# xn and xr turned by VectorE in 32x32 blocks and moved by 16 transfers each

**Trace summary.** The page is one execution under the profiler, slowest core; times in us unless marked ns, Lnnn a source line. Parts: engine busy times, 40 slices in busy tenths (PEclk is TensorE's granted clock), DMA queues, the critical chain, the costliest instruction groups (busy, mean ns, idle before and its releaser), DMA issues.

```text
span 1033.3 us, 24458 instructions
## 1 busy us (share of the span) xinstructions
PE 856.9 (83%) x9197; PEld 367.1 (36%) x9197; DVE 806.4 (78%) x1489; ACT 757.6 (73%) x1043; POOL 649.7 (63%) x1217
## 2 busy tenths in 40 slices
PE   3347888899998989998999989899989998888844
PEld 1102333343433334343434333343434343333322
DVE  2478988979797979889797979798897969794321
ACT  2204777888888888888888888888888887878742
POOL 5412547577766667676777666676767767455752
PEclk9998999999999999999999999999999999999976
DMA  3345343425134251525152342516251423300000
GB/s 99 83 96 87 84 84 84 84 56 108 47 96 82 64 114 54 109 69 94 54 108 49 98 81 63 114 54 115 63 93 53 94 55 79 49 13 23 23 4 17
DMA packets 100646, 74.92 MB, mean 73 GB/s; under 512 B 8488, under 2 KB 100392, under 8 KB 100520
## 3 DMA queue, kind: packets, MB, share of 16 engines
q1 hardware_dynamic: 100528, 73.36, 32.5%
HBM read 39.19 MB, written 34.08 MB: 71 GB/s over the span
## 4 chain that ended last, share of the span: by engine, by line
PE 59%; ACT 18%; issue 11%; DVE 5%; POOL 4%; DMA 2%; SPq 1%; POOLq 0%; ACTq 0%; DVEq 0%
PE sums L380 12%; ACT probs L591 11%; PE ring L341 10%; PE ring L355 8%; PE misc L439 6%; PE ring L365 6%; PE sums L389 5%; PE sums L384 4%; ACT xr L513 2%; DVE neg_max L682 2%; ACT a_out L513 2%; PE misc L417 2%; PE misc L412 2%; PE misc L423 1%; PE misc L451 1%
## 5 line engine op out<-in xcount | busy, mean ns | idle before, releaser
L682 DVE TENSOR_REDUCE neg_max<-ring 128x2 f32<-128x1024 f32 x512 | 619.0, 1216 | 117.1 <-PE ring L355 110.7
L591 ACT ACTIVATE probs<-ring 128x1024 f32<-128x1024 f32 x512 | 512.2, 1022 | 150.0 <-PE ring L341 146.0
L877 POOL TENSOR_SCALAR_AFFINE_SELECT diag<-probs 128x256 f32<-128x256 f32 x512 | 209.5, 410 | 285.9 <-ACT probs L591 263.9
L355 PE MATMUL ring<-k_rows,q_rows 48*128 48x512 bf16 x1024 | 202.1, 393 | 86.3 <-ACT probs L591 70.1
L341 PE MATMUL ring<-q_rows,k_rows 50*128 50x512 bf16 x1024 | 199.1, 387 | 7.8 <-DVE neg_max L682 6.5
L380 PE MATMUL sums<-probs,v_one 128*32 128x512 f32 (+3 forms) x2048 | 192.4, 448 | 0.6 <-DVE sums_t L734 0.3
L389 PE MATMUL sums<-probs,v_one 128*32 128x128 f32 (+2 forms) x1536 | 118.3, 380 | 0.0
L355 PEld LDWEIGHTS ring<-k_rows,q_rows 48*128 48x128 bf16 x1024 | 50.1, 95 | 155.3 <-ACT probs L591 115.5
L384 PE MATMUL sums<-diag,v_only 128*32 128x128 f32 x2048 | 103.4, 274 | 1.3 <-POOL diag L877 1.3
L341 PEld LDWEIGHTS ring<-q_rows,k_rows 50*128 50x128 bf16 x1024 | 49.1, 93 | 154.6 <-issue 104.0
L384 PEld LDWEIGHTS sums<-diag,v_only 128*32 128x32 f32 x2048 | 65.3, 110 | 77.1 <-issue 45.3
(11 more groups left out here) (116 smaller groups left out, 1016.4 us busy)
## 6 DMA issues: line engine op xcount, KB each, us to landing
part_dram<-parts SPq DMA_DIRECT2D x192, 128.0 KB, 2.4
q_rows<-part_dram SPq DMA_DIRECT2D x32, 384.0 KB, 5.9
k_rows<-part_dram SPq DMA_DIRECT2D x32, 384.0 KB, 10.0
x_in<-in_L_attn_embedded_dram SPq DMA_DIRECT2D x16, 256.0 KB, 3.1
xn_dram<-xn SPq DMA_DIRECT2D x16, 256.0 KB, 2.4
xn_res<-xn_dram SPq DMA_DIRECT2D x16, 256.0 KB, 2.9
x_res<-in_L_attn_embedded_dram SPq DMA_DIRECT2D x16, 256.0 KB, 2.9
out_dram<-o_sb SPq DMA_DIRECT2D x16, 256.0 KB, 2.3
```

The lines of the kernel that those rows point to most:

```text
L355: last = nc.tensor.matmul(ring_of("max", b, u)[:, hp, :], q_rows[b % 2][r:r + ROWS, pair, qt * P:(qt + 1) * P], k_rows[b % 2][r:r + ROWS, ...
L591: nc.scalar.activation(probs[s % RING][:, :, :], ring_of("score", b, s)[:, :, :], ACT.Exp, scale=INV_SQRT_S).then_inc(sm["exp_done"], 1)
L682: nc.vector.tensor_reduce(neg_max[:, 2 * (u // T):2 * (u // T) + 2, u % T], ring_of("max", b, u)[:, :, :], AX_X, ALU.max, negate=True).the ...
L877: nc.gpsimd.affine_select(out=diag[s % RING][:, :, :], in_=probs[s % RING][:, :, kt * P:(kt + 1) * P], compare_op=ALU.is_ge, fill=0.0, bas ...
```

**Old kernel.**

| | us |
|---|---|
| time, median of 3 runs | 1033.24 (1032.93 to 1037.15) |
| profiled execution | 1035.03 |
| span in the profile | 1033.3 |
| TensorE busy (matmul) | 856.9 (83%) |
| VectorE busy | 806.4 (78%) |
| ScalarE busy | 757.6 (73%) |
| GpSimd busy | 649.7 (63%) |
| TensorE transposes of xn and xr, both | 22.8 |
| TensorE share of the chain that ended last | 59% |

**Computes.**

```python
xn = layernorm(x)
q, k, v = xn @ Wq.T + bq, xn @ Wk.T + bk, xn @ Wv.T + bv
p = softmax(q @ k.T / sqrt(512)) * triu(ones)     # softmax first, then the mask
a = layernorm(xn + p @ v) * gamma + beta
x = x + layernorm(a)
xr = rms_normalised(layernorm(x))
h = rms_normalised(gelu(xr @ ternary(w_up).T))
out = x + layernorm(h @ ternary(w_down).T)
```

**Change tried.** VectorE turns each 32x32 block of xn and xr in place within its partitions' group (`nc.vector.transpose`), into a new tile `xn_b` or `xr_b`; for xn it clamps that tile. SyncE then issues 16 transfers, one for each pair of a partition group and a column group, each of 32 partitions x 4 runs of 32 floats, that put the blocks where the transpose wants them. TensorE's transposes of xn and xr, the clamp out of PSUM and ScalarE's copy of xrT are gone. To make room, `x1` now shares the tile `z` and `o_sb` the tile `t_sb`, with the waits that this needs. The offsets of the other stages stay.

```diff
             def xn_store(b):
...
+            def xn_move(b):
+
+                wait(sp, sm["xn_clamped"], b + 1)
+                wait(sp, sm["v_ready"], b)
+                for a in range(4):
+                    for c in range(4):
+                        sp.dma_start(xnT[32 * c:32 * c + 32, :].rearrange("j (t a i) -> j t a i", t=T, a=4)[:, :, a, :],
+                                     xn_b[32 * a:32 * a + 32, :, c, :]).then_inc(sm["xnT_moved"], DMA)
...
+            def xr_move(b):
+
+                wait(sp, sm["xr_turned"], b + 1)
+                wait(sp, sm["up_ready"], 2 * b)
+                for a in range(4):
+                    for c in range(4):
+                        sp.dma_start(xrT[32 * c:32 * c + 32, :].rearrange("j (t a i) -> j t a i", t=T, a=4)[:, :, a, :],
+                                     xr_b[32 * a:32 * a + 32, :, c, :]).then_inc(sm["xrT_moved"], DMA)
...
             def slot(n):                                  # SyncE
...
                 if due(n, -74) is not None:
                     xn_store(due(n, -74))
+                if due(n, -73) is not None:
+                    xn_move(due(n, -73))
...
+                if due(n, 69) is not None:
+                    xr_move(due(n, 69))
...
             def up_fill(b, n):
                 if n == 0:
-                    wait(pe, sm["xrT_copied"], b + 1)
+                    wait(pe, sm["xrT_moved"], 16 * DMA * (b + 1))
...
-            def xn_transpose(b):
-                take_misc(sm["xnT_copied"], b + 1)
-                wait(pe, sm["xn_done"], 2 * b + 2)
-                transpose4(xn, "xnT_ready")
-
             def q_project(b):
                 take_misc(sm["q_copied"], b + 1)
-                wait(pe, sm["xnT_copied"], b + 1)
+                wait(pe, sm["xnT_moved"], 16 * DMA * (b + 1))
...
-            def xr_transpose(b):
-                take_misc(sm["xrT_copied"], b + 1)
-                wait(pe, sm["xr_done"], 2 * b + 2)
-                transpose4(xr, "xrT_ready")
...
-            def xr_copy(b):
-                wait(act, sm["xrT_ready"], b + 1)
-                wait(act, sm["up_ready"], 2 * b)
-                nc.scalar.copy(xrT[:, :], misc[:, :]).then_inc(sm["xrT_copied"], 1)
...
             def t_copy(b):
                 wait(act, sm["t_ready"], b + 1)
-                wait(act, sm["o_done"], b)
+                wait(act, sm["stored"], DMA * b)
...
-            def xnT_clamped(b):
-                wait(dve, sm["xnT_ready"], b + 1)
-                wait(dve, sm["v_ready"], b)
-                nc.vector.tensor_scalar(xnT[:, :], misc[:, :], -XN_BOUND, XN_BOUND, ALU.max, ALU.min
-                                        ).then_inc(sm["xnT_copied"], 1)
+            def turn_xn(b):
+                wait(dve, sm["xn_done"], 2 * b + 2)
+                wait(dve, sm["xnT_moved"], 16 * DMA * b)
+                nc.vector.transpose(xn_b[:, :, :, :].rearrange("p t c i -> p (t c i)"),
+                                    xn[:, :, :].rearrange("p t d -> p (t d)")).then_inc(sm["xn_turned"], 1)
+
+            def clamp_xn(b):
+                wait(dve, sm["xn_turned"], b + 1)
+                nc.vector.tensor_scalar(xn_b[:, :, :, :], xn_b[:, :, :, :], -XN_BOUND, XN_BOUND, ALU.max, ALU.min
+                                        ).then_inc(sm["xn_clamped"], 1)
...
+            def turn_xr(b):
+                wait(dve, sm["xr_done"], 2 * b + 2)
+                wait(dve, sm["xrT_moved"], 16 * DMA * b)
+                nc.vector.transpose(xr_b[:, :, :, :].rearrange("p t c i -> p (t c i)"),
+                                    xr[:, :, :].rearrange("p t d -> p (t d)")).then_inc(sm["xr_turned"], 1)
...
             def slot(n):                                  # VectorE, after row_max
...
                 if due(n, -72) is not None:
-                    xnT_clamped(due(n, -72))
                     is_valid(due(n, -72))
+                if due(n, -74) is not None:
+                    turn_xn(due(n, -74))
+                if due(n, -73) is not None:
+                    clamp_xn(due(n, -73))
...
+                if due(n, 69) is not None:
+                    turn_xr(due(n, 69))
```

More of the change, by code:

```diff
@@ L126, in build @@
         xn = sb("xn", [P, T, D])
+        xn_b = sb("xn_b", [P, T, 4, 32])
         xnT = sb("xnT", [P, S])
@@ L146, in build @@
         z = sb("z", [P, T, D])
-        x1 = sb("x1", [P, T, D])
         a_out = sb("a_out", [P, T, D])
@@ L153, in build @@
         rs = {n: sb(f"rs_{n}", [P, 6, T]) for n in "1abc"}
+        xr_b = sb("xr_b", [P, T, 4, 32])
         xrT = sb("xrT", [P, S])
@@ L162, in build @@
         t_sb = sb("t_sb", [P, T, D])
-        o_sb = sb("o_sb", [P, T, D])
         names = """weights_in vectors_in ff_in consts_set ident_set ident_made ones_made one_rows_made one_rows_in
@@ L168, in build @@
         names += """x_loaded stat1 mv1 eps1 pow1 rs1 xn_done valid_done
-            xn_stored xnT_ready xnT_copied q_ready q_copied k_ready k_copied v_ready v_added
+            xn_stored xn_turned xn_clamped xnT_moved q_ready q_copied k_ready k_copied v_ready v_added
             v_placed v_copied high_done mid_done mid_left low_done parts_stored rows_loaded""".split()
@@ L174, in build @@
             stata mva epsa powa rsa norma gam_done beta_done statb mvb epsb powb rsb normb y_done
-            statc mvc epsc powc mulc addc invc rsc xr_done xrT_ready xrT_copied up_ready gelu_done
+            statc mvc epsc powc mulc addc invc rsc xr_done xr_turned xrT_moved up_ready gelu_done
             h2_done h2p_done ssq_ready ssq_copied msq_done rmsh_done rmsh_eps sqh_done
@@ L266, in x_back @@
                              ).then_inc(sm["xres_loaded"], DMA)
+            def xr_move(b):
[5 more added lines that the diff above has]
+                                     xr_b[32 * a:32 * a + 32, :, c, :]).then_inc(sm["xrT_moved"], DMA)
             def o_out(b):
                 wait(sp, sm["o_done"], b + 1)
-                sp.dma_start(out[b].rearrange("(t p) d -> p t d", p=P), o_sb[:, :, :]
+                sp.dma_start(out[b].rearrange("(t p) d -> p t d", p=P), t_sb[:, :, :]
                              ).then_inc(sm["stored"], DMA)
@@ L461, in slot @@
                     sum_step(step_at(n)[0], step_at(n)[1])
-                if due(n, -72) is not None:
-                    xn_transpose(due(n, -72))
                 if due(n, -68) is not None:
@@ L473, in slot @@
                     shift_transpose(due(n, 10), 1)
-                if due(n, 70) is not None:
-                    xr_transpose(due(n, 70))
                 for t, at in enumerate((76, 78, 80, 82)):
@@ L520, in norm_x @@
                     wait(act, sm["xn_stored"], DMA * b)
-                    wait(act, sm["xnT_ready"], b)
+                    wait(act, sm["xn_turned"], b)
                 normalise(xn, x_in, rs["1"], half, "xn_done")
@@ L527, in norm_a @@
                     wait(act, sm["y_done"], b)
-                normalise(a_out, x1, rs["a"], half, "norma")
+                normalise(a_out, z, rs["a"], half, "norma")
             def norm_b(b, half):
@@ L537, in norm_c @@
                     wait(act, sm["rsc"], b + 1)
-                    wait(act, sm["xrT_ready"], b)
+                    wait(act, sm["xr_turned"], b)
                 normalise(xr, y[b % 2], rs["c"], half, "xr_done")
@@ L624, in slot @@
                         norm_c(due(n, at), half)
-                if due(n, 70) is not None:
-                    xr_copy(due(n, 70))
                 for f, at in ((0, 74), (2, 75)):
@@ L745, in scale_z @@
                 wait(dve, sm["inv_done"], 2 * b + g + 1)
-                wait(dve, sm["x1_done"], 2 * b + g - 1)
+                if g == 0:
+                    wait(dve, sm["norma"], 2 * b)
                 nc.vector.tensor_tensor(
@@ L761, in final @@
                     wait(dve, sm["rsd"], b + 1)
-                    wait(dve, sm["stored"], DMA * b)
                 for t in (2 * half, 2 * half + 1):
-                    last = nc.vector.scalar_tensor_tensor(o_sb[:, t, :], t_sb[:, t, :], rs_d[:, 4, t:t + 1],
+                    last = nc.vector.scalar_tensor_tensor(t_sb[:, t, :], t_sb[:, t, :], rs_d[:, 4, t:t + 1],
                                                           y[b % 2][:, t, :], ALU.mult, ALU.add)
@@ L801, in slot @@
                         wait(dve, sm["x1_done"], 2 * due(n, at) + half + 1)
-                        statistics("a", x1, half)
+                        statistics("a", z, half)
                 if due(n, 41) is not None:
@@ L915, in residual @@
                     wait(pool, sm["norma"], 2 * b)
-                nc.gpsimd.tensor_tensor(x1[:, 2 * g:2 * g + 2, :], xn_res[:, 2 * g:2 * g + 2, :],
+                nc.gpsimd.tensor_tensor(z[:, 2 * g:2 * g + 2, :], xn_res[:, 2 * g:2 * g + 2, :],
                                         z[:, 2 * g:2 * g + 2, :], ALU.add).then_inc(sm["x1_done"], 1)
```

**Predicted.** TensorE was taken to bound the kernel (83% busy, 59% of the chain); 18 us of stalls less 1.4 and 3 to 4 leaves about 13 us for each of 16 sequences, about 205 us: 1240 us, range 1150 to 1325.

**Outcome.** The edit cost 30.7% of the run time.

The changed kernel takes 1352.61 us (median of 4 runs, 1348.22 to 1354.49) where the kernel before took 1033.58 us beside it: 1.307 times as long, with a 95% interval from 1.303 to 1.312, so 319 us are lost. The direction was forecast, the size was not: the range ended at 1325 us.

What follows compares the result with a forecast made beforehand.

Steps and rivals of the forecast that it cites:

- SyncE's issues make the operand late: Both moves: 16 issues of about 0.6 us, 9.6 us in all, last landing 2.4 us later; operand about 14.5 us after normalisation.
- The stalls, forecast as 10 and 8 us: TensorE, each sequence: about 10 us longer before the up projection (xr), about 8 us before the query projection (xn).
- The 1.4 us given back for TensorE's transposes: TensorE, each sequence: about 1.4 us back as transposes of xn and xr go, 22.8 us over the run.
- The 3 to 4 us given back because VectorE and ScalarE catch up in the stall: During TensorE's stalls: VectorE and ScalarE catch up, an estimated 3 to 4 us back in each sequence.
- The prediction's way to a faster kernel: SyncE's issues cost at most 0.38 us, operands land in time, only 22.8 us of transposes go: about 1010 us; faster 0.04.

**Why the direction was right and the size was not.**

The measured cause is the chain of 16 issues. With one transfer in place of each 16 the kernel took 1041.67 us and not 1352.61, so 311 of the 319 us hang on the other 15. With a quarter of the bytes in each of 16 transfers it still took 1338.2 us, so it is the number of issues and not what they carry. TensorE's waits for the two moves add up to 302 us, where they were 42 us with one transfer; that is 260 of the 311 us. The other part is TensorE's clock, which falls in the stalls: its own work took 895.5 us, but 838.2 us with idle matmuls put into the stalls (1068.7 us less 230.5 of those) and 838.0 with one transfer. That is 57 us, and the two parts together, 318 us, are a little more than the 311. With the stalls filled the kernel took 1304.48 us, 48 us less, though the operands came no earlier.

Step by step, for a sequence in the middle of the run, which became 20.1 us longer (76.9 against 56.9, over eight sequences) where about 13 had been forecast:

- **That SyncE's issues make the operand late and TensorE then stands** was right. An issue was put at 0.6 us; the 16 took 10.2 to 11.6 us, 0.64 to 0.72 us each with the gap. The landing was put at 2.4 us and took 1.8. In the sequence looked at, xr was at the up projection 12.4 us after its normalisation, forecast as 14.5 (whose parts, 0.7 for the turn, 1.2 for a row maximum ahead of it, 9.6 and 2.4, add up to 13.9): no row maximum went ahead of the turn, and the landing was shorter.
- **The stalls, forecast as 10 and 8 us, 18 together,** measured 9.3 and 6.7 us, 16.0 together. For xn the forecast took about 7 us from the normalisation to the query projection; the trace of the kernel before has 8.0 (518.5 to 526.5 us). At the ends of the run, with less work at hand, the stalls are longer: the first two waits for xn were 18.1 and 18.8 us and the last for xr 25.9.
- **The 1.4 us given back for TensorE's transposes** came only in part and was taken back. With one transfer for each move TensorE was busy 0.9 us a sequence less than before, and a middle sequence still took 57.0 us. The forecast had VectorE's turns fit into its slack; TensorE's waits for VectorE's row maxima went from 0.3 to 1.8 us a sequence in that run and to 1.6 in the changed kernel.
- **The 3 to 4 us given back because VectorE and ScalarE catch up in the stall** are the step that failed. They had no backlog. In the stall of 636 to 645 us VectorE's last maximum ended at 637.9 and it then stood idle for 11.6 us; nothing was ahead to do. TensorE's own waits for ScalarE's probabilities, which a catch-up would have shortened, were 4.6 us a sequence before and 4.4 after.
- **The clock** stood in the sum with no term at all, and that failed with it. It went the other way from the credit: 4.3 us a sequence by TensorE's busy time with and without filled stalls. The up projection's matmuls went from 592 to 1057 ns in the median.

So the sum was 18 - 1.4 - 3.5 = 13 us. The runs show 16.0 us of stalls, 4.3 of slow matmuls, 0.9 less for the transposes and about 0.7 more of small waits, which is 20.1. 16 times 20.1 is 322 us, close to the 319 lost, though the sequences at the ends differ from the middle ones. That the forecast stalls were 2 us too long hid part of the error. The prediction's way to a faster kernel, issues of 0.38 us, did not come: no issue of a move was under 0.58 us.

The page "DMA: Bandwidth & Descriptors" of the Trainium skill, section "Issuing engines are not separate DMA queues", calls the time to initiate a transfer usually small relative to the transfer itself. Here the measurement differs: one issue took 0.60 us against a landing of 1.8 us, a third of it, and 16 in a row took 10.2 us or more. The same page of the Trainium skill, section "Why small descriptors are slow (HBM only)", says that transfers from SBUF to SBUF are spared the penalty for small descriptors. The kernel with a quarter of the runs in each transfer agrees: at 1338.2 us it was not their number that cost.

The page "TensorE: Matmul & The Clock Gate" of the Trainium skill, in its Part 1, has the clock halve when the engine has stood idle, with work at half rate until it rises again. The trace agrees: 0.50 granted in the end of an xn stall and in the first 4.5 us behind it, 1.00 from 621 to 625 us.

Left open: whether issuing from a second engine, or moving the up projection some slots later, would hide the chain, and what the missing transposes would give if VectorE did not turn xn and xr in their place; none of these was tried.

**What to carry to other kernels.**

Count the transfers on the path, not their bytes: n transfers from one engine cost n issues in a row before the last can land, and here that was 10.2 us or more against the 4.1 us (xr) and 8.0 us (xn) that the consumer left. A stall of an engine in a strict-order relay was paid in full here, since VectorE ran dry 1.7 and 2.8 us after TensorE stopped, in stalls of 8.9 and 6.7 us; expect a credit only where a wait for a real backlog stands in the trace. Work moved off the busiest engine gained nothing here: its waits for the engine that took the work over grew by 1.5 us a sequence. And a stall of TensorE wants a second term for slow matmuls behind it: 4.3 us beside stalls of 16.0 us a sequence.

**What the runs showed of the hardware.**

- The issue of a strided SBUF to SBUF transfer took 0.59 us with 32 runs of 128 B and 0.60 us with 128 of them; three quarters of the runs gone hardly shortened it.
- A stall of TensorE of only 3.8 us, with 8 transfers, went with a granted clock of 0.51 in the 3.5 us from 0.2 us before its end. In the same run the two matmuls behind an xn stall of 1.2 us took 1.10 us at a granted clock of 1.00, and those behind an xn stall of 2.1 us took 1.52 us. A sequence grew by 7.7 us with 5.4 us of stalls.
- A fp32 matmul of 384 columns appears as two instructions of 0.33 us at the full clock, 0.66 us in all, so that 16 and 21 of them took 10.6 and 13.8 us and overran the stalls.
